# A bfloat16 product of ones ahead of each group of small products, in the attention part of a fused layer kernel

**Profiler page.** The page is one execution under the profiler, slowest core; times in us unless marked ns, Lnnn a source line. Parts: engine busy times, 40 slices in busy tenths (PEclk is TensorE's granted clock), DMA queues, the critical chain, the costliest instruction groups (busy, mean ns, idle before and its releaser), DMA issues. The chain is left out here.

```text
span 5401.0 us, 213816 instructions
## 1 busy us (share of the span) xinstructions
PE 4756.3 (88%) x95610; PEld 3365.3 (62%) x95610; DVE 3415.9 (63%) x8105; ACT 2068.2 (38%) x3542; POOL 1396.0 (26%) x1813
## 2 busy tenths in 40 slices
PE   5898998898898898899889887499999999999990
PEld 2555555555555555555555555388888888888880
DVE  6777777767777777777777775244444444444447
ACT  3444444444453454444444343032222222223223
POOL 0011121111111112112111111345454545455540
PEclk9898999999998999999899887599999999999995
DMA  1010010010010010001001000122222222222226
GB/s 33 12 32 20 24 32 20 24 31 20 24 31 20 22 30 24 20 24 32 20 23 32 20 24 23 57 37 59 36 56 51 43 53 39 56 53 42 35 39 253
DMA packets 175112, 205.96 MB, mean 38 GB/s; under 512 B 49809, under 2 KB 159458, under 8 KB 170082
## 3 DMA queue, kind: packets, MB, share of 16 engines
q0 software_dynamic: 67808, 68.78, 8.1%
q1 hardware_dynamic: 104194, 108.11, 6.3%
q10 hardware_dynamic: 2304, 16.78, 0.8%
HBM read 106.00 MB, written 85.48 MB: 35 GB/s over the span
## 5 line engine op out<-in xcount | busy, mean ns | idle before, releaser
L1782 PE MATMUL bank<-w2s,hidden_T 128*128 128x256 f32 x4096 | 894.5, 379 | 0.0
L1782 PEld LDWEIGHTS bank<-w2s,hidden_T 128*128 128x128 f32 x4096 | 780.4, 191 | 103.7
L1513 POOL DMA_INDIRECT sum_rows<-result_rows,block_token x256 | 403.1, 1575 | 618.3 <-DVE result_rows L1633 532.3
L1117 PE MATMUL bank<-xT_and_z_out,ctrlW 128*128 128x512 f32 x768 | 452.6, 721 | 2.6 <-issue 2.6
L259 POOL TENSOR_TENSOR router_exp<-router_sorted 128x32 f32<-128x32 f32 x32 | 7.6, 239 | 1671.5 <-DVE router_sorted L234 1671.5
L1628 DVE TENSOR_TENSOR result_rows<-bank,b2s 128x512 f32<-128x512 f32 x128 | 88.5, 692 | 536.3 <-PE bank L1782 536.3
L1661 ACT ACTIVATE product_one<-bank 128x512 f32<-128x512 f32 x128 | 76.5, 597 | 875.3 <-PE bank L1731 875.3
L1731 PE MATMUL bank<-gathered_sums,w_sums 128*128 128x256 f32 x1536 | 375.2, 381 | 8.4 <-DVE product_u L1599 8.4
L1185 PEld LDWEIGHTS bank<-kqi,bd 32*32 32x32 f32 x16384 | 228.7, 117 | 242.7 <-issue 241.8
L1117 PE MATMUL bank<-np,p20W 128*128 128x512 f32 x768 | 373.5, 616 | 4.1 <-DVE conv_out L897 2.3
L1185 PE MATMUL bank<-kqi,bd 32*32 32x48 f32 x16384 | 263.3, 218 | 112.9 <-issue 110.8
(11 more groups left out here) (322 smaller groups left out, 9717.6 us busy)
## 6 DMA issues: line engine op xcount, KB each, us to landing
x<-L_attn_hidden SPq DMA_DIRECT2D x33, 512.0 KB, 3.8
out_squares<-L_attn_hidden SPq DMA_DIRECT2D x32, 512.0 KB, 3.8
x_rows<-x SPq DMA_DIRECT2D x32, 512.0 KB, 3.0
sum_rows<-x SPq DMA_DIRECT2D x32, 512.0 KB, 4.4
sums<-sum_rows SPq DMA_DIRECT2D x16, 1024.0 KB, 6.7
out<-sums ACTq DMA_DIRECT2D x16, 1024.0 KB, 5.6
w1s<-L_ffn_w SPq DMA_DIRECT2D x8, 1024.0 KB, 5.0
w2s<-L_ffn_w SPq DMA_DIRECT2D x8, 1024.0 KB, 7.7
```

Source lines behind the costliest of these rows:

```text
L1117: ins = T.matmul(ps[:, :], l, r, start=k == 0, stop=k == len(parts) - 1)
L1513: nc.gpsimd.indirect_dma_start(out=acc[:, :], out_offset=bass.IndirectOffsetOnAxis(ap=icur[:, h, j, i:i + 1], axis=0), in_=ysb[:, j, i, :] ...
L1782: ins = nc.tensor.matmul(banks[2 * t][:, i * D:(i + 1) * D], hT[:, j, m, s0:s0 + P], w2s[:, par, m, :], start=m == 0, stop=m == MT - 1)
```

**Starting point.**

- median of 3 runs: 5414.15 us (5396.99 to 5434.59)
- the profiled execution's own time: 5402.8 us, span 5401.0 us
- mean granted clock: 0.919
- TensorE (PE) busy: 4756.3 us, 88%
- VectorE (DVE) busy: 3415.9 us, 63%
- ScalarE (ACT) busy: 2068.2 us, 38%
- GpSimd (POOL) busy: 1396.0 us, 26%

**Computes.**

```python
def step(state, inp):                      # gated delta rule, per token
    q_t, k_t, v_t, g_t, b_t = inp
    state = state * jnp.exp(g_t)[..., None, None]
    v_err = (v_t - jnp.einsum('bhkv,bhk->bhv', state, k_t)) * b_t[..., None]
    state = state + jnp.einsum('bhk,bhv->bhkv', k_t, v_err)
    return (state, jnp.einsum('bhkv,bhk->bhv', state, q_t) * scale)
...
ctrl = hidden @ ctrl_W + ctrl_b            # q, k, v, decay, beta, gate
queries = (q_in + ramp * p20_q).reshape(b, s, H, HD)   # keys, values alike
reads = _gated_delta_rule(queries, keys, values, g, beta)
fused = jnp.concatenate([_rmsnorm(reads, mnorm_scale).reshape(b, s, d), normed_p20], axis=-1)
return jax.nn.sigmoid(gate_in) * (fused @ out_W + out_b)
...
x = _layernorm(x + attention(x))
x = _layernorm(x + experts(x))             # top 2 of 8 experts, capacity-limited
```

**Patch.** Before each group of mm1 and of L, TensorE issues one bfloat16 product of a 128x128 matrix of ones with 512 columns of ones into the group's PSUM bank; before each half group of Y and of M, one with 256 columns into that half of the bank. The group then writes over the columns it uses, and no engine reads the others. The product comes after the wait for the bank. Its operands are constants that were already there. That is 32 such products a unit, with 12,288 columns together.

```diff
+                def fill(ps, width=512):
+
+                    T.matmul(ps[:, 0:width], router.all1[:, :], router.all1[:, 0:1].broadcast_to([P, width]), start=True, stop=True)
+
...
                     for t in range(8):
                         ps = rb.take(pe, u, ("mm1", t))
                         pe.sem_inc(passed, 1)
+                        fill(ps)
                         for j in range(8):
                             for r in PAIRS:
...
                         ps = rb.take(pe, u, ("Y", t))
                         pe.sem_inc(passed, 1)
                         for j in range(16):
+                            if j % 8 == 0:
+                                fill(ps[:, j * TILE:], 256)
                             for r in PAIRS:
...
                         ps = rb.take(pe, u, ("M", t))
                         pe.sem_inc(passed, 1)
                         for j in range(16):
+                            if j % 8 == 0:
+                                fill(ps[:, j * TILE:], 256)
                             for r in PAIRS:
...
                         ps = rc.take(pe, u, ("L", c))
                         pe.sem_inc(passed, 1)
+                        fill(ps)
                         for n in range(SETS):
                             for r in PAIRS:
```

**Effect.** The kernel needs nearly the same time, 0.33% more.

The changed kernel takes 5438.02 us against 5417.11 us (medians of 20 runs each). The ratio is 1.0033, with a 95% interval of 1.0021 to 1.0044: slower by about 18 us, a third of a per cent (the medians themselves differ by 21 us).

A forecast was written before the change was run, and what follows sets the result against it. TensorE's instruction stream was taken to bound the attention part, with the clock as second loss. About 125 us net cost against about 190 us back gave -65 us, 5414 to about 5350 us; 8 times in 10 between 5190 and 5530 us.

The forecast's parts named there:

- the size of the clock gain: Attention part: added streaming prevents somewhat more than half of the clock dips, giving about 190 us back.
- All the loss at half clock: Attention part: 727 us at half clock hold at most 363 us of loss, about 310 us weighted with busy share.
- its own 363 x 0.88: Attention part: at most 363 us of half-clock loss, weighted with TensorE's busy share of 0.88; put at about 310 us.
- the forecast of 65 us faster: Whole kernel: net -65 us, from 5414 to about 5350 us; faster by over 1% was given 0.50.
- two large terms: Attention part: about 125 us net cost of the added products against about 190 us back through the clock.
- The mechanism: Attention part: clock dips follow starved stretches of small products; added streaming falls there and prevents somewhat more than half.
- The net cost: Added products: 185 us for 32 units, part of it vanishing in issue gaps before mm1 and L; about 125 us net.
- raw cost: Added products at full clock: 16 x 0.24 + 16 x 0.12 = 5.8 us a unit, 185 us for 32 units.
- 0.12 us had been put down for all: Y and M half groups: a 256-column bfloat16 product costs 0.12 us, taking bfloat16 as a quarter of float32.

**Why the prediction was wrong.**

**What decided the outcome.** The added products cost slightly more than they give back through the clock. They stand in two kinds of places, and only one pays. With only the 512-column products ahead of the mm1 and L groups the kernel took 5393 us against 5419 us (ratio 0.9954), with the mean clock at 0.937 where the kernel before had 0.912 to 0.917 beside it. With only the 256-column products ahead of the half groups of Y and M it took 5467 us (ratio 1.0096), with the clock at 0.916 to 0.921. The second part's loss is larger than the first part's gain, and this makes the change slower (5438 against 5417 us).

**The step that failed is the size of the clock gain.** The prediction said that the added products would prevent somewhat more than half of the dips of the clock and give 190 us back. In the attention part of the two profiled executions the time at half clock fell from 700 to 473 us, by a third, and the number of dips from 104 to 78, by a quarter. TensorE was busy for 187 us of the 227 us that went, and half of this, 94 us, is the gain. All the loss at half clock, which the prediction put at about 310 us (its own 363 x 0.88 is 320), was 290 us, half of the 579 us of busy time; a third of it came back. The profiled execution of the kernel before had a clock of 0.919, above its usual one; from the usual clocks (medians 0.913 and 0.942 of the whole span) the time at half clock fell by 312 us, worth at most 156 us, and about 130 us with the busy share of 0.83 that TensorE had at half clock before. Either way it is far less than 190 us. The direction was wrong too, because the forecast of 65 us faster was a small difference of two large terms.

**Where the dips stayed.** The mechanism was right for the mm1 groups: 21% of their weight loads began at half clock before and 6% after. In one unit TensorE still starved there (2.95 busy us of 5) and the clock stayed at 1.00, where behind such a stretch it had fallen to 0.57. In the L groups one added product a group was not enough: 16% became 14%, and a stretch with 3.33 of 5 us busy was still followed by a clock of 0.71. The forecast counted the products without asking which stretches of starving they would leave as they were.

**The net cost came out near, its parts did not.** The forecast was 185 us of raw cost, of which 60 us would vanish in idle time: 125 us net. In the two profiled executions it was 238 us raw and 105 us of idle time filled: 133 us net. Two errors nearly cancelled, which is luck. From the medians (21 us slower, about 130 us of clock gain) the net cost is about 150 us. One 256-column product costs 0.37 us between two half groups of Y and 0.10 to 0.11 us behind a large product, where 0.12 us had been put down for all. The price between small products is mostly not in the columns: with 32 columns it is still 0.27 us there, and 0.02 us behind a large product. The Trainium skill, in TensorEngine Tiling (Array Packing), section Key Properties, says that changing the tiling mode drains TensorE; it fits that this part appears between small products and hardly behind a large one, where the mode changes in any case. No run separates the drain from other causes. The idle time filled is seen in the "issue" waits at mm1 and L too, which fell from 155 to 94 us over 2500 us of the span.

**The Y and M products were seen as cost but not as nearly useless.** Two thirds of the columns lie ahead of mm1 and L, and the prediction let only those fall into idle time; but it credited the clock gain to the change as a whole and never asked what Y and M give. Before the change only 2% of the weight loads of Y and 7% of those of M began at half clock. Their share of the forecast's raw cost is 16 x 0.12 x 32 = 61 us; alone they cost 52 us after the little clock they gave.

**What held the clock.** Two rival reasons were tried. That the products only delay TensorE, so that its instructions catch up, has fallen as the main one: with each product on one 32x32 square, the "issue" waits of the small groups fell from 274 to 207 us, nearly the 189 us of the changed kernel, and the clock was 0.921. With full 128x128 weights but 32 columns it was 0.916. Only full-array products with 512 columns ahead of mm1 and L raised it much above the usual 0.913 (to 0.937, and to 0.940 with those of 256 columns added). The Trainium skill, in TensorE: Matmul & The Clock Gate, on the clock gate, says that the throttled state is the default and activity releases it; that the clock rose most with the most work added where TensorE starved agrees. Whether the size of the square or the time for which it has the array alone matters is open: the small products ran beside the one-square product, and no run separates the two. Why TensorE waits for "issue" at the small groups is open as well.

**What to carry to other kernels.**

Filler products to hold the clock paid here only where TensorE starves and the clock then falls (26 us of 5419, from those ahead of mm1 and L); elsewhere they were nearly plain cost. Place them where the trace shows the clock falling, and then count again group by group: the L groups starved too and gained little. Price each from start to start in its place: between two half groups of Y it cost over three times what it cost behind a large one. Compare clocks with several executions of the kernel before: its one profile had 0.919 where eight others had 0.912 to 0.917, and hid a fifth of the rise. A gain that is a difference of two terms of over 100 us each should be forecast with both signs open.

**What the runs showed of the hardware.**

- From the start of a full-array product to that of the next 32x32 product it is 0.11 us with 32 columns and 0.21 us with 256. Between two half groups of Y the product adds 0.27 and 0.36 us to the time of both; behind a large product it adds only 0.02 and 0.11 us.
- A one-square product does not hold back the small products behind it: they start within about 0.01 us.
- A trace can lack every MATMUL record of one line while the weight loads are all there, and the time then shows as "issue" idle before the next instruction. The 0.74 us between weight loads, against 0.73 us in the kernel whose records are complete, gave it away.
